# Turning the first attention's output by DMA instead of on TensorE, with its projection a step later

**Profiler page.** The page is one execution under the profiler, slowest core; times in us unless marked ns, Lnnn a source line. Parts: engine busy times, 40 slices in busy tenths (PEclk is TensorE's granted clock), DMA queues, the critical chain, the costliest instruction groups (busy, mean ns, idle before and its releaser), DMA issues. The chain is left out here.

```text
span 3073.4 us, 90311 instructions
## 1 busy us (share of the span) xinstructions
PE 2920.9 (95%) x37582; PEld 1872.8 (61%) x37582; DVE 2386.8 (78%) x4621; ACT 1815.7 (59%) x3340; POOL 1895.2 (62%) x1913
## 2 busy tenths in 40 slices
PE   3999999999999999999999999999999999999985
PEld 1566666666666666666666666666666666666652
DVE  3678888788888788778788888778787887887774
ACT  2456655666655666655666655666665666665644
POOL 2666666666666666566666666666666666656651
PEclk8999999999999999999999999999999999999997
DMA  2021122212212212212221222221212222212212
GB/s 86 15 43 50 36 50 50 53 47 50 40 46 50 56 46 47 43 43 50 57 45 48 43 43 50 57 48 45 44 42 50 57 50 43 46 39 50 50 43 49
DMA packets 315992, 145.68 MB, mean 47 GB/s; under 512 B 283841, under 2 KB 302530, under 8 KB 315586
## 3 DMA queue, kind: packets, MB, share of 16 engines
q1 hardware_dynamic: 303298, 106.34, 16.4%
q0 software_dynamic: 12288, 33.57, 3.8%
HBM read 39.20 MB, written 16.78 MB: 18 GB/s over the span
## 5 line engine op out<-in xcount | busy, mean ns | idle before, releaser
L381 POOL TENSOR_TENSOR e_lo<-e_f,e_hi 128x1024 f16<-128x1024 f32 x256 | 545.0, 2129 | 21.9
L547 ACT ACTIVATE e_f<-scores 128x1024 f32<-128x1024 f32 x256 | 262.7, 1026 | 284.4 <-PE scores L828 270.2
L367 POOL TENSOR_SCALAR_AFFINE_SELECT e_f<-e_f 128x1024 f32<-128x1024 f32 x256 | 281.5, 1100 | 199.9 <-ACT e_f L547 199.2
L478 ACT ACTIVATE q_hi<-ring,bias_qk 128x512 f16<-128x512 f32 x256 | 175.9, 687 | 385.9 <-PE ring L712 385.9
L712 PE MATMUL ring<-xT_hi,w_hi 128*128 128x512 f16 x1024 | 389.6, 380 | 7.2 <-DVE oT_lo L609 5.0
L712 PE MATMUL ring<-xT_lo,w_hi 128*128 128x512 f16 x1024 | 389.1, 380 | 0.0
L712 PE MATMUL ring<-xT_hi,w_lo 128*128 128x512 f16 x1024 | 388.9, 380 | 0.0
L656 DVE TENSOR_REDUCE sum<-f 128x8 f32<-128x1024 f32 x256 | 309.3, 1208 | 4.8 <-ACT f L512 4.8
L693 DVE TENSOR_REDUCE neg_max<-scores 128x8 bf16<-128x1024 f32 x256 | 310.9, 1214 | 2.4 <-PE scores L856 2.0
L678 DVE TENSOR_REDUCE neg_max<-scores 128x8 bf16<-128x1024 f32 x256 | 310.7, 1214 | 1.0 <-PE scores L820 1.0
L599 DVE SCALAR_TENSOR_TENSOR q_lo<-ring,bias_qk,q_hi 128x512 f16<-128x512 f32 x256 | 191.6, 748 | 149.6 <-ACT q_hi L478 149.4
(11 more groups left out here) (151 smaller groups left out, 8619.6 us busy)
## 6 DMA issues: line engine op xcount, KB each, us to landing
h<-h SPq DMA_DIRECT2D x32, 512.0 KB, 3.5
out_dram<-y SPq DMA_DIRECT2D x32, 512.0 KB, 2.8
rows<-in_L_tok_weight_dram,idx POOLq DMA_INDIRECT x128
res<-in_L_tok_weight_dram,idx POOLq DMA_INDIRECT x128, 2.8
qk2T<-qk SPq DMA_TRANSPOSE x128, 4.3
q_hi<-in_L_attn_Wq_dram SPq DMA_DIRECT2D x1, 1024.0 KB
q_lo<-in_L_attn_Wk_dram SPq DMA_DIRECT2D x1, 1024.0 KB
k_hi<-in_L_attn_Wv_dram SPq DMA_DIRECT2D x1, 1024.0 KB
```

The lines of the kernel that those rows point to most:

```text
L367: nc.gpsimd.affine_select(out=ef, in_=ef, compare_op=ALU.is_ge, fill=0.0, base=0, pattern=[[0, 2 * C4], [1, P]], channel_multiplier=-1).th ...
L381: nc.gpsimd.tensor_tensor(e_lo[:, w % 2].rearrange("p b c n -> p (b c n)"), e_f[:, w % 2].rearrange("p b c n -> p (b c n)"), e_hi[:, w % 2 ...
L478: nc.scalar.activation(hi[:, n], b, ACT.Identity, bias=bias_qk[:, w, n:n + 1]).then_inc(high[kind], 1)
L547: nc.scalar.activation(e_f[:, w % 2].rearrange("p b c n -> p b (c n)"), AB[:], ACT.Exp, scale=SCALE1).then_inc(e_exp, 1)
```

**Timings so far.**

| | before |
|---|---|
| median of 3 runs | 3072.68 us |
| profiled execution, its own time | 3075.16 us |
| its span | 3073.4 us |
| TensorE matmul (PE) busy | 2920.9 us, 95% |
| VectorE (DVE) busy | 2386.8 us, 78% |
| ScalarE (ACT) busy | 1815.7 us, 59% |
| GpSimd (POOL) busy | 1895.2 us, 62% |
| granted TensorE clock, mean | 0.989 |
| hardware DMA queue | 106.34 MB, 16.4% of 16 engines |

**Task.**

```python
h = weight[token_ids]                                   # 256 wide
# first attention, on the layer norm of h
q, k, v = (split_heads(ln(h) @ W + b) for W, b in ...)  # 16 heads of 64
scores = q @ k.T / sqrt(64), masked where j > i or j < i - 64
h = h + softmax(scores) @ v -> (128, 1024) @ Wo + bo
# second attention, on the layer norm of h
z = softmax over queries(...) of 16 heads of 16, no mask
z = l2_normalize(z @ Wo2); z = l2_normalize(z @ Wff)
h = h + gelu(z)
```

**Modification.** The scaled output stays in PSUM: the two products with the values of a step lie in two neighbouring banks, VectorE scales both at once in place, ScalarE copies them to f16 (o_hi), and VectorE subtracts the rest (o_lo). Two DMA transposes for each step write oT_hi and oT_lo; the four TensorE transposes and their bank are gone. The projection and all that follows stand one step later in the table. A bank is now given to the job whose turn finds it unused for the longest time. The negated means are now made on GpSimd, and the residual's bias is added in four parts.

```diff
-          "s2": [10 + v for v in range(W)],
+          "s2": [11 + v for v in range(W)],
-          "wo": [6 + 2 * t for t in range(T)],
-          "x2T": [8 + 2 * t for t in range(T)],
+          "res1": [6 + t for t in range(T)],
+          "wo": [7, 9, 11, 12],
+          "x2T": [9 + 2 * t for t in range(T)],
...
-    FIRST = [["x2T", "k", "wo"], ["qk2", "k", "xT", "wf"]]
-    SECOND = [["z", "pv", "q", "v", "o"], ["v2", "pv", "q", "v", "o"]]
+    FIRST = [["qk2", "k", "wo", "wf"], ["x2T", "k", "xT", "wo"]]
+    SECOND = [["v2", "pv", "o", "q", "v"], ["z", "pv", "o", "q", "v"]]
...
-    BANK = {(kind, n): p % 4 for p, (kind, _, n) in enumerate(STEADY)}
+    BANK, used = {}, [0, 1, 2, 3]
+    for p, (kind, _, n) in enumerate(STEADY):
+        if kind == "pv" and n % 2 == 1:
+            b = BANK[kind, n - 1] + 1
+        elif kind == "pv":
+            b = min(range(3), key=lambda x: max(used[x:x + 2]))
+        else:
+            b = used.index(min(used))
+        BANK[kind, n], used[b] = b, p + 4
...
+        def values(w):
+            b = BANK["pv", 2 * w]
+            pv = RG[:, b:b + 2, 0:4 * VW].rearrange("p b (g d) -> p b g d", d=VW)
+            return pv[:, :, :, 0:HD], pv[:, :, :, HD]
...
+                    for d, w in before(s, live, "sm"):
+                        e, t = w // T, w % T
+                        cs = slice(e * C4, (e + 1) * C4)
+                        sp.wait_ge(done["pv"], count(it, 2 * W, d, 2 * w + 2))
+                        sp.sem_inc(sp_past, 1)
+                        ge(sp, made["wo"], count(it, T, d, t + 1 - T))
+                        sp.sem_inc(sp_past, 1)
+                        sp.dma_start_transpose(oT_hi[:, t, cs], o_hi[:].rearrange("p a g d -> p (a g d)")
+                                               ).then_inc(oT_in[t], 16)
+                        sp.dma_start_transpose(oT_lo[:, t, cs], o_lo[:].rearrange("p a g d -> p (a g d)")
+                                               ).then_inc(oT_in[t], 16)
...
             def taken(it, kind, d, n):
+                if kind == "o":
+                    e, t = n // T, n % T
+                    act.wait_ge(o_f, count(it, W, d, n + 1))
+
+                    ge(act, oT_in[(t - 1) % T], 64 * (it - d) + 32 * (e + (t > 0)))
+                    nc.scalar.activation(o_hi[:], values(n)[0], ACT.Copy).then_inc(high[kind], 1)
+                    return
...
                 elif kind == "o":
-                    nc.vector.tensor_tensor(oT_lo[:, t, cs].rearrange("p c n -> p (c n)"), b,
-                                            oT_hi[:, t, cs].rearrange("p c n -> p (c n)"),
-                                            ALU.subtract).then_inc(done[kind], 1)
+                    nc.vector.tensor_tensor(o_lo[:], values(n)[0], o_hi[:], ALU.subtract).then_inc(done["pv"], 2)
...
                 elif kind == "pv":
-                    pv = b[:, 0:4 * VW].rearrange("p (g d) -> p g d", d=VW)
-                    nc.vector.reciprocal(rsum[:, n % 2], pv[:, :, HD]).then_inc(o_r, 1)
-                    dve.wait_ge(o_r, count(it, 2 * W, d, n + 1))
-                    nc.vector.tensor_tensor(o_f[:, n % 2], pv[:, :, 0:HD],
-                                            rsum[:, n % 2].unsqueeze(2).broadcast_to([P, 4, HD]),
-                                            ALU.mult).then_inc(done[kind], 1)
+                    if n % 2 == 0:
+                        return
+                    pv, total = values(n // 2)
+                    nc.vector.reciprocal(rsum[:], total).then_inc(o_r, 1)
+                    dve.wait_ge(o_r, count(it, W, d, n // 2 + 1))
+                    nc.vector.tensor_tensor(pv, pv, rsum[:].unsqueeze(3).broadcast_to([P, 2, 4, HD]),
+                                            ALU.mult).then_inc(o_f, 1)
...
-                elif kind == "o":
-                    pe.wait_ge(done["pv"], count(it, 2 * W, d, 2 * n + 2))
-                    of = o_f[:].rearrange("p a g d -> p (a g d)")
-                    for c in range(C4):
-                        ins = TR(b[:, c * P:(c + 1) * P], of[:, c * P:(c + 1) * P], ident[:])
                 elif kind == "wo":
-                    pe.wait_ge(done["o"], count(it, W, d, T + n + 1))
+                    pe.wait_ge(oT_in[n], 64 * (it - d + 1))
```

More of the change, by code:

```diff
@@ L46, in tower_kernel @@
     AT = {"sm": [w for w in range(W)],
-          "s2": [10 + v for v in range(W)],
+          "s2": [11 + v for v in range(W)],
           "pv": [w + 1 for w in range(W) for _ in range(2)],
           "o": [w + 1 for w in range(W)],
-          "wo": [6 + 2 * t for t in range(T)],
-          "x2T": [8 + 2 * t for t in range(T)],
[L52 to L55, removed]
+          "res1": [6 + t for t in range(T)],
+          "wo": [7, 9, 11, 12],
+          "x2T": [9 + 2 * t for t in range(T)],
+          "qk2": [10 + 2 * t for t in range(T)],
+          "v2": [10 + 2 * t for t in range(T)],
+          "z": [13 + 2 * t for t in range(T)],
+          "wf": [14 + 2 * t for t in range(T)],
           "xT": [-5 for j in range(T // 2)],
@@ L77, in live_in, with banked @@
         return [d for d in SPAN if 0 <= it - d < NG]
-    STEADY = [job for s in range(STEPS) for part in range(2) for job in jobs(s, SPAN, part)]
-    BANK = {(kind, n): p % 4 for p, (kind, _, n) in enumerate(STEADY)}
+    def banked(s, live, part):
+        return [job for job in jobs(s, live, part) if job[0] != "o"]
+    STEADY = [job for s in range(STEPS) for part in range(2) for job in banked(s, SPAN, part)]
+    BANK, used = {}, [0, 1, 2, 3]
[7 more added lines that the diff above has]
+        BANK[kind, n], used[b] = b, p + 4
     LOOP = (3, NG - 1)
@@ L86, in before_on_bank @@
         runs = [(now - i, k, dd, m) for i in (1, 0) for s in range(STEPS) for part in range(2)
-                for k, dd, m in jobs(s, live_in(now - i), part)]
+                for k, dd, m in banked(s, live_in(now - i), part)]
         here = runs.index((now, kind, d, n))
@@ L150, in tower_kernel @@
         rsum = sb("rsum", [P, 2, 4], F32)
-        o_f = sb("o_f", [P, 2, 4, HD], F32)
+        o_hi = sb("o_hi", [P, 2, 4, HD], F16)
+        o_lo = sb("o_lo", [P, 2, 4, HD], F16)
         oT_hi = sb("oT_hi", [P, T, HC, P], F16)
@@ L235, in tower_kernel @@
         o_r = sem("o_r")
+        o_f = sem("o_f")
+        oT_in = [sem(f"oT_in{t}") for t in range(T)]
         qk2_in = [sem(f"qk2_in{b}") for b in range(2)]
@@ L244, in tower_kernel @@
         v2n_ok = sem("v2n_ok")
-        made = {kind: sem(f"made_{kind}") for kind in AT if kind not in ("sm", "s2")}
+        made = {kind: sem(f"made_{kind}") for kind in AT if kind not in ("sm", "s2", "res1", "o")}
         high = {kind: sem(f"high_{kind}") for kind in ("x2T", "qk2", "k", "q", "v", "o", "z", "xT")}
@@ L297, in iteration @@
                         sp.dma_start(idx[:], tok[:, bass.ds(it * T + T, T)]).then_inc(idx_in, 16)
-                    if s == 2 and 0 in live:
+                    if s == 3 and 0 in live:
                         ge(sp, gathered2, count(it, 16 * T, 0, 0))
@@ L310, in iteration @@
                                                qk2[:, 0:2 * H * HALF]).then_inc(qk2_in[t % 2], 16)
-                    if s == 5 and 2 in live:
+                    for d, w in before(s, live, "sm"):
[9 more added lines that the diff above has]
+                                               ).then_inc(oT_in[t], 16)
+                    if s == 6 and 2 in live:
                         ge(sp, out_sum, count(it, 1, 2, 1))
@@ L314, in iteration @@
                         sp.dma_start(out_q[:, bass.ds(it * T - 2 * T, T), :], y[:]).then_inc(stored, 16)
-                    if s == 5 and 1 in live:
+                    if s == 6 and 1 in live:
                         sp.wait_ge(done["wo"], count(it, T, 1, T))
@@ L397, in iteration @@
                         pool.wait_ge(ln1_rs, count(it, 1, -1, 1))
-                        nc.gpsimd.tensor_tensor(shift[:, 0, :], mv[:, 0, :, 0], rstd[:, 0, :], ALU.mult).then_inc(ln1_sh, 1)
+                        for t in range(T):
+                            sh = nc.gpsimd.tensor_scalar(shift[:, 0, t:t + 1], mv[:, 0, t, 0:1], rstd[:, 0, t:t + 1],
+                                                         -1.0, ALU.mult, ALU.mult)
+                        sh.then_inc(ln1_sh, 1)
                     for d, t in at("wo", s, live):
@@ L403, in iteration @@
                         pool.wait_ge(ln2_rs, count(it, T, d, t + 1))
-                        nc.gpsimd.tensor_tensor(shift[:, 1, t:t + 1], mv[:, 1, t, 0:1], rstd[:, 1, t:t + 1],
-                                                ALU.mult).then_inc(ln2_sh, 1)
-                    if s == 3 and 2 in live:
+                        nc.gpsimd.tensor_scalar(shift[:, 1, t:t + 1], mv[:, 1, t, 0:1], rstd[:, 1, t:t + 1], -1.0,
+                                                ALU.mult, ALU.mult).then_inc(ln2_sh, 1)
+                    if s == 4 and 2 in live:
                         pool.wait_ge(ss_ok, count(it, 2 * T, 2, 2 * T))
@@ L424, in iteration @@
```

(35 more changed lines are left out.)

**Effect.** Slower: a run takes 2.8% more time than it did.

The change made the kernel slower: 3159.84 us median against 3073.03 us, a ratio of 1.0281 with a 95% interval of 1.0263 to 1.0299.

What follows compares the result with a forecast made beforehand. The prediction took TensorE, 95% busy, to bound the kernel: 3073 - 135 (transposes and wait) + 10 (drain step) + 15 (held pair), about 2960 us, with a range of 2895 to 3025 us.

Steps and rivals of the forecast that it cites:

- What it no longer has to issue comes off the end: On TensorE: work removed from it shortens the run by as much, unless another engine makes it wait.
- The slot of 0.44 us: On TensorE in each of 256 steps: from the output transposes' start to the next matmul, 113 us in all.
- The term of 135 us: Saving on TensorE from removing the output transposes: 113 us of slots, with the 22.1 us wait in front of them.
- moving the projection and all that follows it one step later adds one drain step, some 10 us: In the table of steps: moving projection and second half a step later costs one more drain step, some 10 us.
- VectorE, at 78% busy, has some room: On VectorE: it loses two small operations per step but waits for ScalarE once more; at 78% it has room.
- A pair of value banks, held until scaling, copy and subtraction are over, costs 10 to 20 us: At the next step's first product: the hold ends near 1506.1, TensorE arrives about 1506.4; some steps miss, 10 to 20 us.
- The durations of its chain: After the value products: reciprocals a quarter microsecond, scaling about 0.7, ScalarE copy 0.6, VectorE subtraction 0.68 us, plus hand-overs.
- The transposing transfers have most of a step or more to land: On the DMA queue: transfers of the attention output have most of a step or more to land; no cost was added.
- The strongest way to the other side: Each step's first product waits, VectorE falls behind on q and v: 0.65 us times 256, about 3110 us; slower had chance 0.08.

**Why the prediction was wrong.**

**The main cause.** The move of the projection and of all that follows it by one step made the kernel slower, not the turning by DMA. With the DMA transposes, the scaling in PSUM, the split and the small changes (banks, negated means, bias) kept and only the old table of steps put back, the kernel took 3033.54 us: 39 us less than before, and 126 us less than the change. The result is these two: -39 + 126 = 87 us. The 39 us belong to all that was kept; the turning by DMA was not tested apart from the rest of it.

**What the 126 us consist of.** Both kernels issue the same TensorE work. With the old table TensorE stood idle for 222.0 us (span 3031.5 less busy 2809.5), with the moved one for 312.2 us: 90 us. The other 35 us are busy time, 2844.4 against 2809.5 us for the same products, with a mean granted clock of 0.978 against 0.989. Seen along the run, one store of the output follows the other after 90.4 us with the old table and after 94.4 us with the moved one (mean of 20 iterations). Between the first and the last store lie 112 us more, and the first comes 13 us later.

**Why the move hurts.** The table is a balance of steps, and the move was not one of the whole table. The products with sums and normalised values of the second attention (z), the projection and the second layer norm had stood in even steps; the first layer norm and the turning of its result stayed in the odd steps, into which they now came. Three waits of TensorE for VectorE came of it. The first stands where VectorE became the fullest, with 11.56 us of work in a step for at most 10.07 us before: z's low part comes late, and the v projection that takes z's bank waited for it, 65 us in all, 41 of them in this one step. The second stands where TensorE became the emptiest: one projection of four was kept in its old step, which left one of the four steps with z only 8.61 us of TensorE work, and TensorE came to z 2.32 us too early there, 71 of the 88 us of waiting ahead of z; moving this projection alone one step later took 62 us off. Third, the q projection lost the transposes that had stood between it and the next score products, and these waited 52 us for it; one step earlier, alone, it took 38 us off. Both together took 90 us off. What is left, 36 us to the old table, is put down to the longer fill (the first store still comes 13 us later) and to the collision of the first layer norm with z (with both repairs 63 us of waiting for z's low part, 2 us with the old table, which in turn pays 45 us for the DMA). This last share is argued and not shown: with that norm alone moved one step on, the wait for z's low part fell by 43 us, but the kernel took 3178.61 us, 19 us more than the change, as the next step had the turning of x on it; the two were not moved together.

**Step by step.** *"What it no longer has to issue comes off the end":* half right. The slot of 0.44 us for the four transposes of a step was read correctly, but with three transposes of four left out of the kernel before, 84 us by that slot, its time fell by 45 us. TensorE ran sooner into waits that the transposes had hidden (its idle time rose by 30 us); at 95% busy it was the pace, but with VectorE and GpSimd close behind. The term of 135 us was too large: without the move the sum promises 120 us (135 less 15 for the held pair), and the change with the old table gave 39 us, with 45 us of waiting for the DMA in it. So the forecast would have missed without the move as well, by some 80 us, though with the right sign.

*That moving the projection and all that follows it one step later adds one drain step, some 10 us:* this is the step that failed. The edges of the run were about of that size (the first store of the output came at 314.8 us, in the kernel before at 297.1 us, and the last four lay 6 us closer together), but the move was treated as a delay and not as a new assignment of work to steps. What each engine has to do in each step was not worked out; the move cost 126 us and not 10.

*VectorE, at 78% busy, has some room:* true of the mean over the run, not of each step: its share fell to 74%, while one step rose to 11.56 us of work and made TensorE wait.

*A pair of value banks, held until scaling, copy and subtraction are over, costs 10 to 20 us:* right in mechanism and size; the trace shows 9.5 us of TensorE waiting for the output's low part, whose subtraction ends the hold on the pair; with the old table it is 21 us. The durations of its chain came out as forecast.

*The transposing transfers have most of a step or more to land:* right in the changed kernel, where no product waits for a transposed output.

*The strongest way to the other side, 3110 us by the held pair and by q and v coming late:* the sign came out, the cause did not. q coming late was 52 us of waiting; the pair was small, and the two larger waits, both at z, were not in it. That its 3110 us lie nearer to the measured 3159.84 us than the forecast does is luck.

**What to carry to other kernels.**

In a pipeline that is laid out by a table of steps, a move by one step is not a delay: write down what each engine has to do in each step before and after, and look for the step that becomes the fullest or the emptiest. Time that leaves the busiest engine is worth only what the next engine is behind; here half of it. When a change mixes a new mechanism with a new schedule, test the mechanism in the old schedule first: here the change without its new schedule was a gain of 39 us, and the schedule turned it into a loss.

**What the runs showed of the hardware.**

The waits ahead of z cost twice. In one iteration of the changed kernel TensorE stood idle there and the granted clock fell behind it; the last row is from behind the same wait one iteration earlier (from:to in us, length, then TensorE, its weight loads, VectorE, ScalarE and GpSimd busy, granted clock, DMA share, GB/s):

```profile
1616.00:1618.00 2.00, 1.80 (x51) 1.22 (x49) 1.42 (x4) 1.42 (x3) 1.91 (x2) 1.00 0.32 66
1618.00:1620.12 2.12, 0.00 (x0) 0.03 (x1) 2.05 (x6) 2.11 (x4) 1.92 (x2) 1.00 0.01 4
1620.12:1623.50 3.38, 3.38 (x58) 2.72 (x58) 1.09 (x2) 3.22 (x5) 2.50 (x3) 0.54 0.42 93
...
1525.39:1528.00 2.61, 2.61 (x60) 1.95 (x61) 0.99 (x1) 2.58 (x4) 1.89 (x2) 1.00 0.36 105
```

After 2.32 us without a matmul, the next 3.38 us ran at 0.54, close to the lower level of 1.2 GHz; the same wait one iteration earlier left it at 1.00. Cut into stretches of 2 us, the trace shows such a fall behind the wait for v2n in 16 of the 32 iterations, each taking about 1.7 us of full-speed time away, 27 us in all; with the old table there is one between 130 and 2900 us, behind a wait of 2.01 us. That is most of the 35 us of busy time between these two kernels, whose mean clocks are 0.978 and 0.989.

VectorE makes v2n in two operations of 0.29 us each (median). They took 1.86 us in step 1, until 1571.28, while GpSimd made e_lo, the low part of the exponentials, from 1568.81 to 1570.94; the longest single one took 2.07 us. The Trainium skill, "SBUF — State Buffer", section "SBUF: two separate sides", says that an operation of VectorE with two SBUF inputs and a GpSimd operation that reads SBUF exclude each other for a whole instruction. The trace agrees, as far as one overlap shows it. Over the run v2n took 75.3 us of VectorE in the changed kernel and 65.7 us with the old table; that this difference comes from such meetings is not shown.

A DMA transpose of 128x512 f16 took 1.19 to 1.27 us of its queue to issue and landed 2.4 to 2.5 us after (medians for the high and the low part); 512 of them raised the queue's share of the DMA engines from 16.4% to 27.6%. In the changed kernel TensorE does not wait for them; with the old table, where the first sequence's projection comes one step earlier, it waits 45 us.
